# Grouped-query attention of a vision tower: the attention of one chunk and the projections of the next in one instruction stream

## What was changed

The loop over the chunks is turned around: the projections of chunk 0 run alone, then each chunk's attention carries the projections of the next one, cut into pieces, between its steps; the last chunk's attention carries none. A list built at compile time places the pieces by estimated costs into 60 gaps (ten slots of six). Q, K, V and the input's parts get two buffers each. The rotation is now two products accumulated in PSUM (identity times x·cos, rotation times x·sin, with GpSimd making both factors) instead of one product and two VectorE operations. All projections share one PSUM bank, the rotations, means and turns another, the transposed probabilities one instead of two. The exponential of a slot comes after the slot's copies on ScalarE. The high part of the split input is made by ScalarE, the low part by VectorE.

```diff
+        g_ps, r_ps = PS[:, 7, 0:CT], PS[:, 0, 0:CT]
+        pt_ps, o_ps = PS[0:S, 5, 0:QT * S], PS[:, 6, 0:QT * S]
+        fill = []
+        for m in range(NQ7):
+            fill += [("gemm", m, i) for i in range(4)]
+            if 1 <= m <= NR7:
+                fill.append(("rope", m - 1, 0))
+            if m == 3:
+                fill.append(("mean", 0, 0))
+            if m == 7:
+                fill.append(("var", 0, 0))
+        fill += [("turn", 0, 0), ("turn", 1, 0)]
+        cost = dict(gemm=0.68, rope=0.9, mean=0.45, var=0.45, turn=0.85)
+        gaps = []
+        for i in range(GROUPS + TAIL):
+            tail = i >= TAIL
+            gaps += [0.75 if i < GROUPS else 0.0] + ([0.45, 0.75, 0.75, 0.75, 0.3] if tail else [0.0] * 5)
+        whole = sum(gaps) + sum(cost[x] for x, _, _ in fill)
+        sched, at, now = [], 0, 0.0
+        for j, piece in enumerate(gaps):
+            now += piece
+            here = []
+            while at < len(fill) and (now < whole * (j + 1) / len(gaps) or j == len(gaps) - 1):
+                here.append(fill[at])
+                now += cost[fill[at][0]]
+                at += 1
+            sched.append(here)
...
+        def project_p(pe, d, p, what, m, i):
...
+            if what == "gemm":
...
+                        pe.wait_ge(QA.sem, QA.at(f"ev{m - 1}", d))
+                for k in (2 * i, 2 * i + 1):
+                    for w_part, x_part in ((0, 0), (0, 1), (1, 0)):
+                        mm = pe.matmul(g_ps, w[:, k, w_part, f * P:f * P + P], xs[p][:, x_part, k, :],
+                                       start=k == 0 and w_part + x_part == 0, stop=k == KT - 1 and w_part == 1)
...
+            elif what == "rope":
+                r_free(pe, what, m, d)
+                pe.wait_ge(QG.sem, QG.at(f"sin{m}", d))
+                pe.matmul(r_ps, ident, tcos[m % 2], start=True, stop=False)
+                pe.matmul(r_ps, const("rotate"), tsin[m % 2], start=False, stop=True).then_inc(QP.done(f"rope{m}"), 1)
...
+        def project_v(v, d, p, nxt, what, m, i):
+
+            if what == "rope":
+                v.wait_ge(QA.sem, QA.at(f"hi{m}", d))
+                dst = qs7[p][:, m] if m < KT else ks7[p][:, m - KT]
+                v.tensor_tensor(dst[:, 1], r_ps, dst[:, 0], ALU.subtract).then_inc(QV.done(f"lo{m}"), 1)
+            elif what == "mean":
+                ln_v2(v, d, nxt, r_ps)
+            elif what == "var":
+                ln_v4(v, d, r_ps)
+                ln_v5(v, d)
+
+        def split_a7(a, d, p):
+            a.wait_ge(LV.sem, LV.at("out", d))
+            a.activation(xs[1 - p][:, 0], xn, ACT.Copy).then_inc(QH.done("hi"), 1)
+
+        def split_v7(v, d, p):
+            v.wait_ge(QH.sem, QH.at("hi", d))
+            v.tensor_tensor(xs[1 - p][:, 1], xn, xs[1 - p][:, 0], ALU.subtract).then_inc(SX.done("lo"), 1)
...
             @block.scalar
...
+                for what, m, i in fill:
+                    project_a(a, 0, 0, what, m, i)
+                QH.here = 0
+                split_a7(a, 0, 0)
+
+                def attend(c, slot, more):
...
+                    for i in range(GROUPS + TAIL):
+                        g = i - TAIL
+                        for k in range(6):
+                            if k == 5 and i < GROUPS:
+                                a.wait_ge(V.sem, V.at(f"mask{i}", c))
+                                a.activation(s7[i % 3], s7[i % 3], ACT.Exp).then_inc(AC.done(f"exp{i}"), 1)
+                            if g >= 0 and 1 <= k <= 4:
+                                u = k - 1
+                                a.wait_ge(PE.sem, PE.at(f"P{g}_{u}", c))
...
+                                a.activation(pt7[u % 2], pt_ps, ACT.Copy).then_inc(AC.done(f"pt{g}_{u}"), 1)
+                            if more:
+                                for what, m, part in sched[6 * i + k]:
+                                    project_a(a, c + 1, 1 - slot, what, m, part)
+                                if (i, k) == (7, 4):
+                                    QH.here = 0
+                                    split_a7(a, c + 1, 1 - slot)
...
             @block.tensor
...
+                    for i in range(GROUPS + TAIL):
+                        g = i - TAIL
+                        for k in range(6):
+                            if k == 0 and i < GROUPS:
...
+                            if g >= 0 and 1 <= k <= 4:
...
+                            if g >= 0 and k >= 2:
...
+                            if more:
+                                for what, m, part in sched[6 * i + k]:
+                                    project_p(pe, c + 1, 1 - slot, what, m, part)
```

More of the change, by code:

```diff
@@ L1844, in build @@
         units = list(enumerate(units))
[L1845 to L1851, removed]
+        NQ7, NR7, TAIL = 12, 10, 2
+        o = W_AT + KT * D + 2 * KT * 256
+        q0_at, k0_at, vT7, raw_at = o, o + CW, words(o + CW + 2 * CT, 2, CT), o + CW + 4 * CT
+        assert raw_at + 2 * CT <= STAGE_AT
+        q1_at, k1_at = STAGE_AT, STAGE_AT + CW
+        s3_at = k1_at + 2 * CT
+        assert s3_at + 3 * GH * S <= STAGE_AT + SLOTS * STAGE_W
+        o = STAGE_AT + SLOTS * STAGE_W
+        v7 = [words(o + i * CB * 256, CB, 256, rows=S) for i in range(2)]
+        o += 2 * CB * 256
+        tcos = [words(o + i * CT, CT) for i in range(2)]
+        tsin = [words(o + (2 + i) * CT, CT) for i in range(2)]
+        o += 4 * CT
+        pt7 = [words(o + i * QT * S, QT * S, rows=S) for i in range(2)]
+        o += 2 * QT * S
+        mx7 = [words(o + 16 * i, GH, rows=S) for i in range(3)]
+        sum7 = [words(o + 48 + 16 * i, GH, rows=S) for i in range(3)]
+        assert o + 96 <= XS1_AT
+        raw = [words(raw_at + i * CT, CT) for i in range(2)]
+        v7_all = [words(STAGE_AT + SLOTS * STAGE_W + i * CB * 256, CB, 256) for i in range(2)]
+        pt7_all = [words(o - 2 * QT * S + i * QT * S, QT * S) for i in range(2)]
+        V.layer([f"clear{i}" for i in range(4)], 1)
         with nc.Block() as block:
@@ L1854, in _ @@
             def _(v):
-                clear_rest(v, pt_all[0], pt_all[1], v7_all)
+                clear_rest(v, *v7_all, *pt7_all)
         V.close()
[L1858 to L1871, removed]
@@ L1872, in build @@
-        PE.layer(pe_names)
+        qs7 = [parts(at, KT, CT) for at in (q0_at, q1_at)]
+        ks7 = [parts(at, 2, CT) for at in (k0_at, k1_at)]
+        s7 = [words(s3_at + i * GH * S, QT, QT, S, rows=S) for i in range(3)]
+        g_ps, r_ps = PS[:, 7, 0:CT], PS[:, 0, 0:CT]
[9 more added lines that the diff above has]
+                fill.append(("var", 0, 0))
@@ new lines, in build @@
+        assert at == len(fill)
+        r_before, last = {}, ("turn", 1)
+        for what, m, _ in fill:
+            if what != "gemm":
+                r_before[what, m] = last
+                last = (what, m)
+        QP, QA = Steps(sem("projection_tensor_steps")), Steps(sem("projection_scalar_steps"))
+        QV, QG = Steps(sem("projection_vector_steps")), Steps(sem("projection_gpsimd_steps"))
+        QP.layer([f"{x}{m}" for x, m, i in fill if x in ("rope", "turn") or (x == "gemm" and i == 3)])
@@ new lines, in build @@
+        QA.layer([y for x, m, i in fill for y in
+                  ([f"ev{m}"] if (x, i) == ("gemm", 3) else [f"hi{m}"] if x == "rope" else
+                   [f"vt{m}"] if x == "turn" else [])])
+        QV.layer([f"lo{m}" for m in range(NR7)])
+        QG.layer([f"{x}{m}" for m in range(NR7) for x in ("cos", "sin")])
+        ln_open(LN_BY_VECTOR)
+        SX.layer(["lo"])
+        QH = Steps(sem("split_scalar_steps"))
+        QH.layer(["hi"])
+        WA.layer([f"hi{u}" for u, _ in units], 1)
@@ new lines, in build @@
+        WV.layer([f"lo{u}" for u, _ in units], 1)
+        V.layer([x for i in range(GROUPS + 3) for x in
+                 ([f"ctx{i - 3}"] if i >= 3 else []) + ([f"sum{i - 1}", f"rcp{i - 1}"] if 0 < i <= GROUPS else [])
+                 + ([f"max{i}", f"mask{i}"] if i < GROUPS else [])])
+        AC.layer([x for i in range(GROUPS + TAIL) for x in
+                  ([f"pt{i - TAIL}_{u}" for u in range(QT)] if i >= TAIL else []) + ([f"exp{i}"] if i < GROUPS else [])])
+        G.layer([f"norm{i}" for i in range(GROUPS)])
@@ new lines, in build, with round_before, r_free @@
+        PE.layer([x for i in range(GROUPS + TAIL) for x in
+                  ([f"S{i}"] if i < GROUPS else [])
+                  + ([f"{x}{i - TAIL}_{u}" for x, u in (("P", 0), ("P", 1), ("O", 0), ("P", 2), ("O", 1), ("P", 3),
+                                                        ("O", 2), ("O", 3))] if i >= TAIL else [])])
+        def round_before(e, steps, name, d):
+            if not (isinstance(d, int) and d == 0):
+                e.wait_ge(steps.sem, steps.prev(name, d))
+        def r_free(pe, what, m, d):
+            who, k = r_before[what, m]
+            if who == "rope":
+                pe.wait_ge(QV.sem, QV.at(f"lo{k}", d))
+            elif who == "mean":
```

(237 more changed lines are left out.)

## The computation

```python
# h: (32, 65, 1024); x = layernorm(h); H = 32 heads, KV = 8, D = 32
xq = (x @ wq + bq).reshape(B, S, H, D)
xk = (x @ wk + bk).reshape(B, S, KV, D)
xv = (x @ wv + bv).reshape(B, S, KV, D)
q, k = _rope(xq, cos, sin), _rope(xk, cos, sin)
k, v = jnp.repeat(k, 4, axis=2), jnp.repeat(xv, 4, axis=2)
scores = jnp.einsum('bqhd,bkhd->bhqk', q, k) / jnp.sqrt(32.)
probs = jax.nn.softmax(scores, axis=-1)
h = h + jnp.einsum('bhqk,bkhd->bqhd', probs, v).reshape(B, S, E)
```

## The kernel as it stood

| what | value |
|---|---|
| time, median of 3 runs | 5146.03 us |
| the profiled execution's own time, and its span | 5148.83 us, 5147.1 us |
| PE (matmul) busy over the span | 3979.0 us, 77% |
| DVE (VectorE) busy | 3367.1 us, 65% |
| ACT (ScalarE) busy | 1434.8 us, 28% |
| POOL (GpSimd) busy | 1246.0 us, 24% |
| mean granted TensorE clock | 0.844 of full speed |
| the layer of the change: first projection's bias copy to last addition to h | 3801.29 to 4664.67 us |
| the next layer, 4700 to 4800 us: PE busy, granted clock | 89.45 us, 0.94 |

### Profiler output for the unedited kernel

One profiled execution on the slowest core, in us unless ns is written; L12 is line 12 of the kernel. 1 busy time (PEld: TensorE's weight loads), 2 busy tenths in 40 slices (PEclk: granted clock), 3 DMA queues, 4 the chain that ended last, 5 costly groups with the idle time before them and its releaser, 6 DMA issues. The chain is left out here.

```text
span 5147.1 us, 86811 instructions
## 1 busy us (share of the span) xinstructions
PE 3979.0 (77%) x34338; PEld 3128.6 (61%) x34338; DVE 3367.1 (65%) x3447; ACT 1434.8 (28%) x2628; POOL 1246.0 (24%) x670
## 2 busy tenths in 40 slices
PE   0379888998888978766767766778978888786888
PEld 0267666776676867654444444445757767675777
DVE  8854546445564664566999999995666556665444
ACT  1432223222221004312444444441022222222000
POOL 2321323223230000001556555650002212120000
PEclk9788777887778989876999999998986677777999
DMA  0310000000020000000000000001010000002000
GB/s 24 148 66 26 19 18 17 26 26 18 15 111 18 0 0 0 9 0 37 34 34 33 34 33 34 33 0 72 0 49 2 1 2 2 1 2 78 17 17 25
DMA packets 18176, 139.61 MB, mean 27 GB/s; under 512 B 3772, under 2 KB 4424, under 8 KB 6504
## 3 DMA queue, kind: packets, MB, share of 16 engines
q1 hardware_dynamic: 17896, 135.48, 6.8%
HBM read 109.65 MB, written 24.76 MB: 26 GB/s over the span
## 5 line engine op out<-in xcount | busy, mean ns | idle before, releaser
L325 PE MATMUL banks<-arena 128*128 128x260 bf16 x4864 | 1360.9, 280 | 170.3 <-DVE arena L379 103.0
L326 PE MATMUL banks<-arena 128*128 128x260 bf16 x4864 | 1351.9, 278 | 0.0
L327 PE MATMUL banks<-arena 128*128 128x260 bf16 x4864 | 1351.1, 278 | 0.0
L1579 POOL TENSOR_TENSOR arena<-arena 128x1040 f32<-128x1040 f32 x256 | 629.3, 2458 | 1296.6 <-POOLq L1507 868.4
L1677 PE MATMUL banks<-arena 128*128 128x260 f32 x2048 | 572.1, 428 | 219.9 <-DVE arena L1612 219.1
L325 PEld LDWEIGHTS banks<-arena 128*128 128x128 bf16 x4864 | 477.0, 98 | 291.3 <-issue 156.4
L1677 PEld LDWEIGHTS banks<-arena 128*128 128x128 f32 x2048 | 408.3, 208 | 380.6 <-DVE arena L1612 314.9
L1600 DVE TENSOR_TENSOR_SCAN arena<-banks,arena 128x1040 f32<-128x1040 f32 x256 | 591.7, 2312 | 8.6 <-issue 5.3
L326 PEld LDWEIGHTS banks<-arena 128*128 128x128 bf16 x4864 | 483.8, 99 | 110.8 <-issue 0.9
L1640 ACT ACTIVATE banks<-arena 128x256 f32<-128x256 f32 x1024 | 425.8, 463 | 375.6 <-DVE arena L1600 375.6
L327 PEld LDWEIGHTS banks<-arena 128*128 128x128 bf16 x4864 | 476.0, 98 | 83.8
(11 more groups left out here) (233 smaller groups left out, 5243.9 us busy)
## 6 DMA issues: line engine op xcount, KB each, us to landing
arena<-bc_scratch SPq DMA_DIRECT2D x8, 4160.0 KB, 13.7
arena<-h_scratch SPq DMA_DIRECT2D x16, 1040.0 KB, 5.0
arena<-in_qkv_w SPq DMA_DIRECT2D x12, 1024.0 KB, 4.9
h_scratch<-arena SPq DMA_DIRECT2D x1, 8320.0 KB, 22.3
out_h<-arena SPq DMA_DIRECT2D x8, 1040.0 KB, 3.9
arena<-in_base_w SPq DMA_DIRECT2D x8, 1024.0 KB, 8.1
h_scratch<-arena SPq DMA_DIRECT2D x7, 1040.0 KB, 4.6
arena<-h_scratch SPq DMA_DIRECT2D x1, 7280.0 KB, 21.3
```

The costliest lines, as they stand in the source:

```text
L325: pe.matmul(out, w_of(k, 0), x_of(k, 0), start=first and k == 0, stop=False)
L326: pe.matmul(out, w_of(k, 0), x_of(k, 1), start=False, stop=False)
L327: mm = pe.matmul(out, w_of(k, 1), x_of(k, 0), start=False, stop=last and k == kts - 1)
L1579: g.tensor_tensor(st[i % ST], ux[:, m, :].unsqueeze(1).broadcast_to([P, UN, CT]), words(BC_AT + slot * BC_W + q * UW, UN, CT), ALU.mult).t ...
```

## Forecast, written ahead of the run

TensorE's own work was to bound the attention: 79 us a chunk plus 8 of waits, 87; 45 + 7 x 87 + 66 = 720 us instead of 866, 146 less. Forecast 5000 us, 8 times in 10 between 4962 and 5058.

## Timing with the edit

The edit saved 0.69% of the run time.

The changed kernel takes 5110.28 us (median of 5 runs, 5103.34 to 5117.49); the kernel before takes 5150.09 us beside it (5141.68 to 5154.57). The ratio is 0.9931 with a 95% interval of 0.992 to 0.9943: shorter by some 40 us (0.7%), clear of the noise, where 146 us were forecast.

The account below looks back on a forecast made before the run.

Parts of the forecast that it names:

- The direction and the bound: Whole kernel faster, chance 0.94; in the attention stage TensorE's own work 79 us a chunk, VectorE's 54 us, no longer the limit.
- 8 us per chunk for in-order waits: Attention loop: allowance added to TensorE's 79 us a chunk for engines taking work in program order, making 87 us.
- ScalarE held by the wide square: Attention loop: one of the named sources of in-order waits, within the 8 us a chunk, with no size of its own.
- The clock: Attention stage: the denser TensorE stream should hold the high clock, as the next stage does at 0.94, instead of 0.74.
- The single banks: Attention loop: one bank for projections and one for transposed probabilities cause in-order waits, within the 8 us a chunk.
- The ends: Attention layer: the first chunk's projections (45 us) and the last chunk's attention (66 us) stay alone.
- The way to a slower kernel: Attention loop: each slot waits for a 2 to 4 us layernorm operation, low clock; period 113 us, about 5170 us; slower 0.04.

## Afterwards

### Why the prediction was wrong in its size

The main cause of the outcome: filling TensorE's softmax waits with the next chunk's projections did shorten the attention layer, from 863.4 to 800.9 us in the profiles, but the forecast had it at 720. The interleaved order made new waits inside it, the longest of them 6.57 us in every chunk for one square that ScalarE took too early, and 26.0 us were lost again in the layer behind it. So 40 us of the forecast 146 us remained.

- **The direction and the bound were right.** The forecast said that TensorE's own work would be the larger part of the period, 79 us per chunk, with VectorE down to 54 us. VectorE is busy 314.15 us in six periods, so 52.4 us each. With two layernorm operations moved to other places in their engines' order and TensorE's loops of both layers written out, a period came down to 85.1 us with TensorE busy 80.0 of them, and the kernel to 4989.22 us. That this is near the 5000 us forecast for the change as it stood does not bear the forecast out: it took four further edits.
- **The step that failed most: 8 us per chunk for in-order waits, so a period of 87 us.** It measured 100.2 us, 13 more, which is 92 us over seven chunks: TensorE waited 15.3 us per chunk instead of 8, and its own work took 84.9 us instead of 79, part of it at the low clock. The forecast had named ScalarE held by the wide square, but at the wrong size. ScalarE took the square at the start of a slot, 6.51 us before VectorE's centering was done. The copies of transposed probabilities stood behind it, and TensorE waited 6.57 us in every chunk that carries projections. With the square moved behind the slot's exponential, and nothing else, the kernel took 5053.0 us, 57 less. With VectorE's sum of squares moved out of the way of the addition to h as well, it took 5022.38 us, and its periods averaged 87.8 us (4437.51 minus 3910.64, over 6). That is nearly the forecast 87.
- **The clock was half right.** The forecast had the denser stream hold the full clock. It rose from 0.73 to 0.92 and fell to its low level (1.2 instead of 2.4 GHz) behind each wait of 6.57 us and behind six of the seven waits of 2.3 to 2.5 us ahead of the values, so that eight value products took 1.07 instead of 0.64 us. Without those waits and jumps the same products over six periods had a clock of 1.00 and took 480.02 us of TensorE instead of 509.13. A wait cost its own length and then some microseconds more.
- **A term was missing: the cost of TensorE's jumps back, in a layer that the change does not touch.** Behind each of three jumps of the last layer's loop, TensorE waited some 1.9 and 3.8 us (1.87 and 4.07 at the first) for nothing that the profile shows, and then ran at the low clock; a chunk took 63.9 us instead of the 54.0 to 55.6 of the kernel before. With that loop written out for its eight chunks the kernel took 5087.44 us, 23 less. With 32 tiny products set ahead of the loop, which move its code and run while TensorE waits there anyway, it took 5090.31 us, 20 less. The two new places for the layernorm operations leave TensorE's code as it is, and with them a chunk behind a jump still took 59.9 to 65.3 us. So the cost hangs on where the loop's code stands. That the longer attention code made the loss by moving this loop fits all of these runs, but no run changed the attention's length alone. The Trainium skill (Runtime: NRT & Kernel Launch, Instruction fetch mechanics) says that a taken branch whose target is outside the loaded window waits for a fetch; the issue waits behind the jumps agree. Why one place costs more than another was not tried.
- **The attention's own jumps** were a smaller part: with its TensorE loop written out too, 5070.63 us, 17 less than with the last layer's alone. They were no new cost: in the kernel before, TensorE has seven issue waits, 20.7 us in all, at the jumps of this layer's loop, and after the change four, 11.3 us in all.
- **The single banks**, given in the forecast as another source of waits, were not the main one: with the same banks, and the square and the sum of squares in other places, the kernel gained 88 us (5110.28 to 5022.38). What two banks would give was not tried.
- **The ends were a little better than forecast.** Prologue and last chunk had been put at 45 + 66 = 111 us; the layer's 800.9 us less seven periods of 100.2 us leave 100.
- **The way to a slower kernel** (every slot waiting for a layernorm operation of 2 to 4 us at the low clock, a period of 113 us) was the mechanism that acted, but in two of ten slots. Its price was added up wrongly: by the forecast's own terms, 26 us more in each of seven periods, it comes to 5182 us and not 5170.

### What to carry to other kernels

When two chains of work share engines that run their instructions in the order of the program, an operation should stand in an engine's order where its input is already there. Read for each wide helper operation what the engine holds up behind it: one square placed too early cost 57 us here, and at its new place TensorE waited 0.67 us for it. When a program gets longer, look at the layers that did not change too: compare them stretch by stretch in both profiles, and look for issue waits behind the backward jumps of their loops.

### What the runs showed of the hardware

Shifting a TensorE loop by 32 tiny products changed the chunks behind its jumps from 63.9 us to between 55.1 and 58.7 us; the same loop in the kernel before needed 54.0 to 55.6 us there. TensorE was already at the low clock in the products right behind a wait of 2.44 us (1.07 us for eight value products). But that is not so each time: behind a wait of 2.42 us, with the square moved, the first eight took 0.65 us and the next eight 1.08. And the issue waits at one and the same place of the code differ between two rounds of a loop by up to 0.3 us (2.92 and 2.59 us in one, 2.88 and 2.88 us in the next).
